# Seven q and k projection tiles as 64-row matmuls into two PSUM banks

## What was changed

Seven tiles of q and k (the first tile of duos 4, 5, 6, 8, 9, 10 and 12) are made by 24 matmuls of 64 rows in place of 12 of 128 rows. The upper 64 rows of each chunk are summed into the tile's bank, the lower 64 into the other free bank. ScalarE writes upper sum plus bias to SBUF, VectorE adds the lower sum to it, ScalarE rounds that to the high part, and GpSimd, in the next even unit, subtracts to get the low rest. Both banks count as left when VectorE has added.

```diff
--- before.py
+++ after.py
@@ -63,6 +63,7 @@
 }
 for _n, _tile in enumerate(QK_ORDER[7:]):
     FILL[4 + _n] = ([_tile], [])
+ROW_TILES = [FILL[duo][0][0] for duo in (4, 5, 6, 8, 9, 10, 12)]
 FILL[13] = ([("W", 0), ("W", 1)], [])
 EARLY_H = {14: [(0, (0, 1))], 15: [(0, (2,)), (1, (0, 1))]}
 
@@ -84,6 +85,8 @@
                 _turn = 1
             for _tile in _first + _second:
                 BANK_USERS.append((_tile, _free[_turn]))
+                if _tile in ROW_TILES:
+                    BANK_USERS.append((("LOWER",) + _tile, _free[1 - _turn]))
                 _turn = 1 - _turn
         if _k >= 0 and _k % SC == 0:
             for _half in range(2):
@@ -200,6 +203,7 @@
         kk = place("kk", 96, [P, 2, 2, L], F32R)
         qq = place("qq", 112, [P, 2, 2, L], F32R)
         qk_side = {"K": kk, "Q": qq}
+        qk_whole = {"K": place("kk_whole", 96, [P, 2, 2, L]), "Q": place("qq_whole", 112, [P, 2, 2, L])}
         t_split = place("t_split", 96, [P, 2, CH, L], F32R)
 
         v_sb = place("v_sb", 128, [P, SC, C])
@@ -297,6 +301,7 @@
         ready = {k: sem(f"{k}_tile_ready") for k in ("QK", "V", "W")}
         evacuated = {k: sem(f"{k}_tile_evacuated") for k in ("QK", "V", "W")}
         qk_tile_hi = sem("qk_tile_hi")
+        row_upper, row_summed = sem("row_tile_upper"), sem("row_tile_summed")
         scores_ready, max_ready, exp_done = ([sem(f"{n}{h}") for h in range(2)] for n in (
             "scores_ready", "max_ready", "exp_done"))
         max_joined, shift_ready, weight_ready, sums_weighed, sum_ready, factor_ready = (sem(n) for n in (
@@ -341,6 +346,10 @@
 
             if user[0] == "PV":
                 return a_raw, 2 * user[1] + user[2] + 1
+            if user[0] == "LOWER":
+                user = user[1:]
+            if user in ROW_TILES:
+                return row_summed, ROW_TILES.index(user) + 1
             kind, n = tile_count(user)
             return evacuated[kind], n * (CH if kind == "W" else 1)
 
@@ -442,6 +451,21 @@
                 if CH - 1 in chunks and 2 in passes:
                     mm.then_inc(ready[tile_count(t)[0]], 1)
 
+            def row_tile(t):
+                kind, pair, half = t
+                lower = ("LOWER",) + t
+                for user in (t, lower):
+                    pe.wait_ge(*left_bank(bank_user_before(user)))
+                pe.wait_ge(qk_split, 2 * pair + (1 if (kind == "Q") == (pair > 0) else 2))
+                n = 0 if kind == "Q" else P
+                all_steps = [(c, a, m) for c in range(CH) for a, m in SPLITS]
+                for at, (c, a, m) in enumerate(all_steps):
+                    for h, user in enumerate((t, lower)):
+                        rows = slice(HD * h, HD * (h + 1))
+                        mm = pe.matmul(tile_ps[BANK[user]], wqk[pair][rows, a, c, n:n + P], xn[rows, m, c, cols(half)],
+                                       start=(at == 0), stop=(at == len(all_steps) - 1))
+                mm.then_inc(ready["QK"], 1)
+
             def scores(k):
                 pair, s = k // SC, k % SC
                 if s % 4 == 0:
@@ -525,7 +549,10 @@
                 first, second = FILL.get(duo, ([], []))
                 scores(2 * duo)
                 for t in first:
-                    fill_tile(t, WHOLE)
+                    if t in ROW_TILES:
+                        row_tile(t)
+                    else:
+                        fill_tile(t, WHOLE)
                 for j, chunks in EARLY_H.get(duo, ()):
                     projection(j, chunks)
                 scores(2 * duo + 1)
@@ -743,7 +770,16 @@
 
                     act.wait_ge(scores_ready[-1], SC * (pair - 1))
                 add = bias0[:, BK, pair:pair + 1] if kind == "K" else bq_scaled[:, pair:pair + 1]
+                if t in ROW_TILES:
+                    nc.scalar.activation(qk_whole[kind][:, pair % 2, HI, cols(half)], ps, ACT.Identity, bias=add).then_inc(row_upper, 1)
+                    return
                 nc.scalar.activation(qk_side[kind][:, pair % 2, HI, cols(half)], ps, ACT.Identity, bias=add).then_inc(qk_tile_hi, 1)
+
+            def row_tile_hi(t):
+                kind, pair, half = t
+                act.wait_ge(row_summed, ROW_TILES.index(t) + 1)
+                nc.scalar.activation(qk_side[kind][:, pair % 2, HI, cols(half)], qk_whole[kind][:, pair % 2, LO, cols(half)], ACT.Copy)\
+                    .then_inc(qk_tile_hi, 1)
 
             def attention_hi(pair):
                 act.wait_ge(pv_done, SC * (pair + 1))
@@ -804,6 +840,10 @@
                 if k % 2 == 0:
                     for t in tiles_of("QK", k // 2, 0):
                         qk_tile(t)
+                else:
+                    for t in tiles_of("QK", k // 2, 0):
+                        if t in ROW_TILES:
+                            row_tile_hi(t)
                 if k % SC == 1 and k > SC:
                     attention_hi(k // SC - 1)
                 if k % SC == 2 and k > SC:
@@ -911,6 +951,12 @@
 
             def qk_tile(t):
                 kind, pair, half = t
+                if t in ROW_TILES:
+                    whole = qk_whole[kind]
+                    dve.wait_ge(row_upper, ROW_TILES.index(t) + 1)
+                    nc.vector.tensor_tensor(whole[:, pair % 2, LO, cols(half)], tile_ps[BANK[("LOWER",) + t]],
+                                            whole[:, pair % 2, HI, cols(half)], ALU.add).then_inc(row_summed, 1)
+                    return
                 dve.wait_ge(qk_tile_hi, QK_ORDER.index(t) + 1)
                 ps = tile_ps[BANK[t]]
                 side = qk_side[kind]
@@ -1405,10 +1451,21 @@
                 nc.gpsimd.tensor_tensor(w_total[half][:, :], wkv_raw[:, 0, cols(half)] if c == 1 else w_total[half][:, :],
                                         wkv_raw[:, c, cols(half)], ALU.add).then_inc(w_summed, 1)
 
+            def row_tile_lo(t):
+                kind, pair, half = t
+                pool.wait_ge(qk_tile_hi, QK_ORDER.index(t) + 1)
+                low = qk_side[kind][:, pair % 2, LO, cols(half)]
+                nc.gpsimd.tensor_tensor(low, qk_whole[kind][:, pair % 2, LO, cols(half)],
+                                        qk_side[kind][:, pair % 2, HI, cols(half)].bitcast(F32), ALU.subtract)\
+                    .then_inc(evacuated["QK"], 1)
+
             for k in range(UNITS):
                 if k > 0:
                     joined_sums(k - 1)
                 if k % 2 == 0:
+                    for t in tiles_of("QK", k // 2 - 1, 0):
+                        if t in ROW_TILES:
+                            row_tile_lo(t)
                     if k >= NF4_THIN_UNIT:
                         for step in nf4_steps(k):
                             nf4_line_of(step)
```

## The program it belongs to

```python
def _L0_conv_ref(x, gn_w, gn_b, w_qkv, b_qkv, w_proj, b_proj):   # x: (8, 512, 32, 32)
    ...
    xn = _group_norm(xf, gn_w, gn_b)                             # (B, 512, 1024)
    qkv = jnp.einsum('oc,bcl->bol', w_qkv, xn) + b_qkv[None, :, None]
    ch = C // N_HEADS                                            # 64
    qkv = qkv.reshape(B * N_HEADS, 3 * ch, L)
    q, k, v = (qkv[:, :ch], qkv[:, ch:2 * ch], qkv[:, 2 * ch:])
    scale = 1.0 / math.sqrt(math.sqrt(ch))
    weight = jnp.einsum('bct,bcs->bts', q * scale, k * scale)
    weight = jax.nn.softmax(weight.astype(jnp.float32), axis=1).astype(weight.dtype)
    a = jnp.einsum('bts,bcs->bct', weight, v)
    a = a.reshape(B, C, L)
    h = jnp.einsum('oc,bcl->bol', w_proj, a) + b_proj[None, :, None]
    return (xf + h).reshape(B, C, Hs, Ws)
```

## Where the time went without the edit

| | us |
|---|---|
| median of 3 runs | 367.94 (367.91 to 388.98) |
| the profiled execution | 368.62 |
| its span, slowest core | 366.8 |
| TensorE busy | 345.6 (94%) |
| VectorE busy | 269.1 (73%) |
| ScalarE busy | 173.4 (47%) |
| GpSimd busy | 179.4 (49%) |
| TensorE busy in the stretch 100 to 180 us | 79.84 of 80 |
| VectorE, ScalarE, GpSimd busy in that stretch | 65.2, 56.3, 54.8 |

### One profiled run, no edit

One profiled execution on the slowest core, in us unless ns is written; L12 is line 12 of the kernel. 1 busy time (PEld: TensorE's weight loads), 2 busy tenths in 40 slices (PEclk: granted clock), 3 DMA queues, 4 the chain that ended last, 5 costly groups with the idle time before them and its releaser, 6 DMA issues.

```text
span 366.8 us, 5198 instructions; the slowest of 8 cores (365.3 to 366.8 us)
## 1 busy us (share of the span) xinstructions
PE 345.6 (94%) x1766; PEld 235.4 (64%) x1766; DVE 269.1 (73%) x403; ACT 173.4 (47%) x418; POOL 179.4 (49%) x299
## 2 busy tenths in 40 slices
PE   0898999999999999999999999999989999999985
PEld 0875665755455555555444467688877778878774
DVE  2598847678888877788887359599993365489776
ACT  1191656554786668766766834323522421223300
POOL 0123133557776667676444588759530500148430
PEclk9999999999999999999999999999999999999999
DMA  7933400000006100000830001500030000000023
GB/s 186 299 145 103 130 2 1 0 3 0 0 2 156 76 0 1 3 0 0 207 81 3 1 1 44 187 0 2 0 114 2 2 1 0 2 0 0 2 86 143
DMA packets 5209, 18.18 MB, mean 50 GB/s; under 512 B 960, under 2 KB 1472, under 8 KB 4288
## 3 DMA queue, kind: packets, MB, share of 16 engines
q1 hardware_dynamic: 5184, 17.86, 15.9%
HBM read 15.76 MB, written 2.10 MB: 49 GB/s over the span
## 4 chain that ended last, share of the span: by engine, by line
PE 63%; DVE 17%; issue 7%; ACT 6%; POOL 4%; DMA 3%; SPq 0%; DVEq 0%; POOLq 0%; ACTq 0%
PE fill L405 13%; PE scores L457 12%; PE pv_ps L405 12%; PE scores L405 8%; PE pv_ps L470 8%; PE fill L470 6%; DMA x_in<-in_x 3%; DVE neg_max L940 3%; POOL total L1460 2%; DVE ke L1117 2%; ACT xn L775 2%; ACT probs L790 2%; DVE centred_t L1085 1%; PE pv_ps L595 1%; DVE wq L1197 1%
## 5 line engine op out<-in xcount | busy, mean ns | idle before, releaser
L790 ACT ACTIVATE probs<-scores,neg_max 128x512 f32<-128x512 f32 x128 | 86.3, 686 | 54.1 <-DVE neg_max L940 54.0
L940 DVE TENSOR_REDUCE neg_max<-scores 128x2 f32<-128x1024 f32 x64 | 76.4, 1217 | 24.8 <-PE scores L457 24.8
L457 PE MATMUL scores<-qq,kk 64*128 64x512 f32 x384 | 54.0, 410 | 1.7 <-ACT probs L790 1.7
L457 PEld LDWEIGHTS scores<-qq,kk 64*128 64x128 f32 x384 | 33.5, 184 | 27.1 <-issue 13.0
L1365 POOL TENSOR_TENSOR max_shift<-joint_max,neg_max 128x4 f32<-128x4 f32 x32 | 10.8, 338 | 43.1 <-DVE joint_max L947 43.1
L405 PE MATMUL pv_ps<-xn,wqk 128*128 128x512 f32 x120 | 29.9, 397 | 1.7 <-DVE xn L1023 1.7
L470 PE MATMUL pv_ps<-probs,vs 128*64 128x512 f32 x128 | 30.1, 601 | 0.8 <-POOL vs L1391 0.7
L470 PE MATMUL fill<-probs,vs 128*64 128x512 f32 x128 | 29.8, 600 | 0.0
L405 PEld LDWEIGHTS pv_ps<-xn,wqk 128*128 128x128 f32 x120 | 22.0, 188 | 8.7 <-issue 4.3
L790 ACT ACTIVATION_READ_ACCUMULATOR probs<-scores,neg_max 128x1 f32 x128 | 25.8, 202 | 0.0
L1391 POOL TENSOR_TENSOR vs<-v_sb,factor 128x128 f32<-128x128 f32 x64 | 24.2, 400 | 2.5
(11 more groups left out here) (197 smaller groups left out, 666.3 us busy)
## 6 DMA issues: line engine op xcount, KB each, us to landing
x_in<-in_x SPq DMA_DIRECT2D x4, 512.0 KB, 8.4
raw_qk<-in_w_qk SPq DMA_DIRECT2D x4, 512.0 KB, 14.2
wkv_raw<-in_w_kv SPq DMA_DIRECT2D x1, 2048.0 KB, 10.3
x_res<-in_x SPq DMA_DIRECT2D x4, 512.0 KB, 8.2
out<-tok SPq DMA_DIRECT2D x7, 256.0 KB, 2.0
raw_v<-in_w_v SPq DMA_DIRECT2D x1, 1024.0 KB, 13.6
raw_p<-in_w_proj SPq DMA_DIRECT2D x1, 1024.0 KB, 6.3
nf_q<-in_qidx SPq DMA_DIRECT2D x1, 1024.0 KB, 9.2
```

Of the source, the lines that this page charges most:

```text
L457: mm = pe.matmul(s_ps[half][:, cols(h)], kk[rows, pair % 2, a, s * P:(s + 1) * P], qq[rows, pair % 2, m, cols(half)], start=(n == 0), stop ...
L790: nc.scalar.activation(probs[at][:, h, cols(half)], s_ps[half][:, cols(h)], ACT.Exp, bias=neg_max[:, at, half, h:h + 1], accum_out=row_sum ...
L940: nc.vector.tensor_reduce(neg_max[:, k % DEEP, half, :], s_ps[half][:, :].rearrange("p (h n) -> p h n", h=2), AX_X, ALU.max, negate=True). ...
```

## Expected

TensorE was taken to bound the changed loop, with softmax running beside it. Tiles -2.6, bank waits +2.5 and GpSimd +0.8 summed to +0.7 us, so 368.6 us, range 366.4 to 371.0; within 2% had chance 0.94.

## Measured

Run time went up by 0.72%.

The changed kernel takes 370.97 us (median; before, measured beside it, 367.97 us). The ratio is 1.0072, with a 95% interval of 1.0052 to 1.0092: 2.6 us slower, between 1.9 and 3.4. The profiled execution took 370.38 us with a span of 368.2 us (before 368.62 and 366.8). Both medians take in disturbed executions, in which some cores had a low granted clock (411.92 us in one); the ratio and the 2.6 us leave them out.

What follows compares the result with a forecast made beforehand.

Steps and rivals of the forecast that it cites:

- The edges between matmul shapes: Where TensorE passes between 64-row and full-height matmuls: a tile shaped like its neighbours should save about 0.37 us.
- Seven tiles 2.6 us: On TensorE, in the loop: the seven changed tiles, each without its changes of shape, together save 2.6 us.
- The handovers, 3 x 0.85 us: At steps 4, 8 and 12, one half of the values slides behind VectorE's evacuation: 2.5 us more in all.
- GpSimd, 0.8 us: In two steps (units 18 and 22) the added subtraction meets a weight sum: 0.4 us of TensorE wait each.
- The forecast's worst case: The GpSimd pass lands in the way in all seven steps, delaying scaled values by 1.3 us each: 377 us.

## Review

### Why the prediction came near and where it failed

The prediction was 368.6 us (366.4 to 371.0): no change over 2%, a little slower. Measured were 370.97 us against 367.97, ratio 1.0072. The side was right and the time is just inside the range, but the loss is 2.6 us, not 0.7. Three terms were wrong, and they partly cancel: of the 2.6 us that the tiles were to save only some 1.6 came, the 0.8 us for GpSimd did not come at all, and a fall of the clock, about 1.0 us on the slowest core, was missing; 0.6 us stay unexplained. That the time lies in the range is in part luck. Below, a duo is one step of the loop, over two blocks of keys (units).

**Main cause.** At three places in the loop the lower sum of a row tile (one made by 64-row matmuls) lies in the PSUM bank in which the first half of the next head pair's values is summed. TensorE must wait there until VectorE has evacuated the tile, behind its softmax maxima, where before only the second half waited. The first of the three stops, 1.93 us long in place of 0.65, also takes the clock with it on some cores. Moving just these three tiles to that bank, in the kernel before, cost 0.86 us at each place and made the kernel slower by the ratio 1.0076. Making only the four other tiles as row tiles took the loss away: 367.86 us, ratio 0.9987. A sole row tile at the first handover (duo 4) gave 370.77 us, ratio 1.0064: 0.76 us of longer wait, and about 1.6 us of lower clock.

**The edges between matmul shapes: about right.** The prediction gave 0.37 us a tile for staying in one shape, though its two terms, 0.19 us behind the scores and 0.14 in the tile (2.96 against 2.82), add up to 0.33. TensorE's scores and tile together are 0.34 us shorter (1.50 + 2.72 us after, 1.60 + 2.96 before). The records of the single matmuls show one more part, which neither sum has: the first pair of the second scores takes 0.23 us from start to start in place of 0.34, so about 0.45 us of TensorE time went per tile. The Trainium skill, TensorEngine Tiling (Array Packing), section Key Properties, says that a change of tiling mode drains TensorE; these traces agree: the changes of shape on the two sides of a tile cost about 0.4 us in all. That is an estimate, the 0.45 us less 0.05, since inside a tile full matmuls start every 0.231 us and pairs every 0.227.

**"Seven tiles 2.6 us": failed.** The step took every saved TensorE microsecond as time of the kernel. In the four inner duos (those without a handover) only 0.13 us of the 0.34 to 0.45 arrived (9.72 to 9.59 us), because the second unit's scores then wait for ScalarE's last exponential of the first. Leaving another 0.45 us of matmuls out of each such tile left those duos at 9.59 us. The kernel before was busy on TensorE throughout and yet only 0.13 us a duo from a second limit. So the four tiles gave 0.55 us, not 1.5.

**The handovers, 3 x 0.85 us: right in size, incomplete in effect.** The prediction let one half of the values slide behind VectorE's evacuation each time. The bank alone costs 0.86 us each, 2.56 in all. At the second and third handover the faster shape and a VectorE step of 0.68 in place of 0.75 us give 0.49 back, net 0.37 each. At the first nearly nothing comes back, net 0.80: there VectorE waited for GpSimd's sum 1.31 us (0.87 before), since that sum stands behind two steps on weights that end 7.1 us into the duo in both kernels. So earlier scores did not bring an earlier evacuation; it began 9.14 us into the duo, and 9.13 before.

**GpSimd, 0.8 us: failed.** The prediction put 0.4 us of TensorE wait on each of two duos in which the new subtraction meets a sum of weights. With full-height tiles and only the new way out of the bank (copies, VectorE's step, subtraction) the nine duos, 4 to 12, took 89.1 us, against 89.24 before. Of the two duos with a weight sum, 9 grew by 0.05 us and 11 by nothing. The forecast's worst case, 377 us by 1.3 us of delay in all seven steps, is excluded with it.

**Missing: the clock.** Steady, the loop is 1.0 us longer (-0.55 + 0.80 + 2 x 0.37). Most of the rest comes from TensorE's granted clock. TensorE's stop in duo 4 grew to 1.93 us, and behind it the clock fell from 1.00 to 0.50 on some cores, for about 3 us: two cores in the profiled execution, whose nine duos took 91.6 and 91.9 us where the others took 90.2. With the row tile in duo 4 alone it was five cores, 91.6 against 90.0. The kernel's time is that of its slowest core, so it pays when the clock falls on a core that is late anyway: in the profiled execution the slowest core, one with the fall, took 368.2 us and the slowest without it 367.4, so 0.8 us of its 1.35 counted. Over the four executions compared, the slowest core took 368.7 us on average, against 366.7 in the kernel before (35 executions measured beside the experiments): 2.0 us, of which 1.0 is steady and 1.0 is left for the clock. The last 0.6 us to the ratio's 2.6 lie outside these spans or in the spread of few executions (1.9 to 3.4 us); their cause is open. The Trainium skill, TensorE: Matmul & The Clock Gate, Part 1, says that an idle TensorE goes back to 1.2 GHz and that the monitor behind it runs freely, not in step with the kernel. The 0.50 after the stop agrees with the first, though the stop was only 1.93 us long and TensorE was at work again when the clock fell; the spread over cores with the same stop is in line with the second, which no run here tests.

With the tile of duo 4 made full-height again and the six others left as row tiles, 2.3 of the 2.6 us went (368.85 us, ratio 1.0010). Of these 2.3, 0.80 are its steady loss; that most of the other 1.5 are the clock is read from the records of two profiled executions, in which an affected core loses 1.35 to 1.7 us, and from the spans of all executions with the row tile in duo 4 alone, whose mean over all cores is 1.6 us longer than before, where 0.76 is steady. Why the clock does not fall behind the stop of 1.85 us with the tiles of the kernel before in the other bank stays open. It is no chance of one execution: there the mean span is 2.6 us longer and the steady loss 2.56. The two kernels differ in the length of the stop, 1.85 against 1.93 us, and in the shape of the tile's matmuls shortly before it; no kernel here set either by itself.

### What to carry to other kernels

When a tile takes a second bank, ask first who uses that bank next: the price here was not the doubled evacuation but the 0.86 us by which the next user slid at each handover. Before adding up savings on a busy engine, look how far the nearest other chain is behind it; here that was 0.13 us a step, and all beyond it was lost. And where one stop of TensorE grows, look at the granted clock behind it on every core, since the slowest core sets the time.

### What the runs showed that I had not expected

- A single stop of 1.92 to 1.94 us, in a loop that otherwise keeps TensorE busy, is followed by a clock of 0.50 on five of eight cores, which costs 1.65 us more, nearly as long as the stop itself; the three others had the same stop and kept 1.00.
- A pair of 64-row matmuls keeps the pace of one full-height matmul, 0.227 and 0.231 us from start to start inside a tile: 24 took 2.72 us between neighbours of their own shape, 12 full ones 2.96 us between neighbours of the other.
- VectorE's plain addition of a bank and an SBUF tile, and the maximum of the two as well, took 0.68 us where the fused add and subtract took 0.75. With full-height tiles in their old bank, each handover was 0.06 us shorter for it.
